# Norms of q and k refined by single-tensor reductions on VectorE in the macaron stages

**Profiler page.** One profiled execution on the slowest core, in us unless ns is written; L12 is line 12 of the kernel. 1 busy time (PEld: TensorE's weight loads), 2 busy tenths in 40 slices (PEclk: granted clock), 3 DMA queues, 4 the chain that ended last, 5 costly groups with the idle time before them and its releaser, 6 DMA issues. The chain is left out here.

```text
span 973.5 us, 28555 instructions; the slowest of 8 cores (964.6 to 973.5 us)
## 1 busy us (share of the span) xinstructions
PE 835.1 (86%) x9821; PEld 672.1 (69%) x9821; DVE 841.2 (86%) x2974; ACT 790.0 (81%) x2463; POOL 682.0 (70%) x823
## 2 busy tenths in 40 slices
PE   2799999999999999998667946899989998999885
PEld 1477877878777877877545634677767777777665
DVE  6899999999999999997258857899999999999961
ACT  3489999999999999999437834798889889988971
POOL 4788888888888888785410008788888888885650
PEclk9999999999999999999868987899999999999995
DMA  7421322332323332312000017212523233231110
GB/s 202 112 79 51 93 76 73 94 70 77 86 61 94 85 84 73 84 44 51 1 17 1 2 33 190 55 51 68 138 56 102 64 105 89 56 90 53 34 31 6
DMA packets 52682, 68.84 MB, mean 71 GB/s; under 512 B 16829, under 2 KB 37178, under 8 KB 52538
## 3 DMA queue, kind: packets, MB, share of 16 engines
q1 hardware_dynamic: 52538, 67.01, 26.6%
HBM read 35.34 MB, written 0.20 MB: 37 GB/s over the span
## 5 line engine op out<-in xcount | busy, mean ns | idle before, releaser
L639 ACT ACTIVATE f_pr<-f_pr,f_mn 128x96 f32<-128x96 f32 x672 | 244.5, 369 | 17.2 <-DVE f_mn L746 15.3
L548 POOL TENSOR_TENSOR f_qk<-f_qk,f_swap 128x512 f32<-128x512 f32 x168 | 214.3, 1281 | 23.3 <-DVE f_swap L712 23.3
L746 DVE CUSTOM_DVE_ANT_0 f_pr<-f_psS,mask,f_norms 128x96 f32<-128x96 f32 x672 | 176.2, 311 | 3.4 <-PE f_psS L837 2.4
L558 POOL TENSOR_TENSOR f_pr<-f_pr,f_rden 128x384 f32<-128x384 f32 x168 | 136.0, 827 | 36.9 <-DVE f_rden L752 36.7
L817 PE MATMUL f_psQ<-w_high,f_xs_high 128*128 128x512 f32 x252 | 124.1, 492 | 29.8 <-DVE f_swap L712 15.0
L639 ACT ACTIVATION_READ_ACCUMULATOR f_pr<-f_pr,f_mn 128x1 f32 x672 | 130.0, 193 | 0.0
L708 DVE TENSOR_TENSOR f_qk<-f_psQ,f_tabs 128x512 f32<-128x512 f32 x168 | 115.1, 685 | 9.1 <-ACT f_sq L618 8.9
L554 POOL TENSOR_TENSOR f_qk<-f_qk,f_norms 128x512 f32<-128x512 f32 x84 | 87.6, 1043 | 46.8 <-DVE f_norms L738 45.0
L712 DVE TENSOR_TENSOR f_swap<-f_psQ,f_tabs 128x512 f32<-128x512 f32 x168 | 114.6, 682 | 3.3 <-POOL f_qk L548 0.6
L618 ACT ACTIVATE f_sq<-f_psQ 128x512 f32<-128x512 f32 x168 | 96.9, 587 | 18.8 <-PE f_psQ L817 16.3
L845 PE MATMUL f_psTP<-eye,f_pr 128*96 128x128 f32 x672 | 104.9, 279 | 6.3 <-ACT f_prT L646 4.3
(11 more groups left out here) (131 smaller groups left out, 1861.6 us busy)
## 6 DMA issues: line engine op xcount, KB each, us to landing
f_v_half<-f_v SPq DMA_DIRECT2D x42, 384.0 KB, 5.0
f_v_half<-f_v SPq DMA_DIRECT2D x42, 256.0 KB, 3.7
f_wstage<-in_L_ffn_Wqkv SPq DMA_DIRECT2D x24, 384.0 KB, 5.3
f_wstage<-in_L_ffn_Wqkv SPq DMA_DIRECT2D x15, 512.0 KB, 6.4
f_wo<-in_L_ffn_Wo SPq DMA_DIRECT2D x12, 512.0 KB, 5.9
f_w<-in_L_ffn_W SPq DMA_DIRECT2D x12, 341.0 KB
f_v_half<-f_v SPq DMA_DIRECT2D x30, 128.0 KB, 2.7
f_qk<-in_L_ffn_Wqkv SPq DMA_DIRECT2D x6, 256.0 KB, 8.5
```

Of the source, the lines that this page charges most:

```text
L548: nc.gpsimd.tensor_tensor(chunk, chunk, swap[:, k % 2, :], ALU.add).then_inc(rot_ready, 1)
L558: nc.gpsimd.tensor_tensor(group, group, rden[:, 4 * k:4 * k + 4].unsqueeze(2).broadcast_to([P, 4, KEYS]), ALU.mult).then_inc(p_ready, 1)
L639: last = nc.scalar.activation(pr[:, hd, :], pr[:, hd, :], ACT.Exp, scale=-1.0, bias=mn[:, hd:hd + 1], accum_out=row_sum[:, hd:hd + 1])
L746: last = nc.vector.tensor_tensor_reduce(pr[:, hd, :], S[e][:, k % SU * KEYS:(k % SU + 1) * KEYS], const["mask"][:, int(t == 0), :], norms[ ...
```

**Starting point.**

| what | value |
|---|---|
| time, median of 3 runs | 974.74 us (970.88 to 976.43) |
| span of the profiled execution | 973.5 us |
| busy over the span: TensorE, VectorE, ScalarE, GpSimd | 86%, 86%, 81%, 70% |
| VectorE sum of squares, L722, 128x512, f1 | 668 ns between 40 and 450 us, 663 ns over the run |
| VectorE reciprocal, L752, 128x8, f1 | 197 ns |
| ScalarE logarithm, exponential, 128x32, f1 (L622, L624) | 223, 231 ns |
| ScalarE logarithm, exponential, 128x16, f2 (L622, L624) | 211, 218 ns |
| VectorE norm step in f2, 128x16 (L727, L732, L735, L738) | 387, 174, 175, 606 ns |

**Reference program.**

```python
def l2norm(t):
    return t / jnp.maximum(jnp.linalg.norm(t, axis=-1, keepdims=True), 1e-12)

def attn_layer(x, Wqkv, qs, ksc, Wo):          # 16 heads of 64
    q, k, v = jnp.split(x @ Wqkv, 3, -1)       # then split into heads
    q = l2norm(q) * qs
    k = l2norm(k) * ksc
    q = q * cos * scale + rotate_half(q) * sin * scale
    inv = 1.0 / scale
    k = k * cos * inv + rotate_half(k) * sin * inv
    out = local_attention(q, k, v)             # windows of 32, softmax
    return out @ Wo

x = x + 0.5 * macaron(_layernorm(x))
x = x + alibi_attention(_layernorm(x))
x = x + 0.5 * macaron(_layernorm(x))
```

**Modification.** The sum of squares is scaled in the Square itself. The lower bound is a maximum over a pair (the sum, a constant) instead of a scale and maximum with constants. ScalarE writes the exponential three times beside the bounded sum (`cube`), and one copy of it times -3. A product over the four entries gives s·r·r·r, and a sum over (s·r·r·r, -3r) gives -2 times the refined norm. The rotary tables and the mask take up the factor -2.

```diff
-MASKED = 1e24 * QK_SCALE * 2 ** 10
+MASKED = -0.5e24 * QK_SCALE * 2 ** 10
...
-    scale, inv = scale * f(-QK_SCALE * R_UP), inv * f(R_UP)
+    scale, inv = scale * f(0.5 * QK_SCALE * R_UP), inv * f(-0.5 * R_UP)
...
-        ss, ssm, ln_ss, root, step_a, step_b = [sb(n, [P, 2, HEADS]) for n in (
-            "ss", "ssm", "ln_ss", "root", "step_a", "step_b")]
+        ss, cube, last_two = sb("ss", [P, 2, HEADS, 2]), sb("cube", [P, 2, HEADS, 4]), sb("last_two", [P, 2, HEADS, 2])
+        ln_ss = sb("ln_ss", [P, 2, HEADS])
...
-                    nc.scalar.activation(sq[:, k % 2, :], QKV[(k + 1) % 2][:, :], ACT.Square).then_inc(sq_ready, 1)
+                    nc.scalar.activation(sq[:, k % 2, :], QKV[(k + 1) % 2][:, :], ACT.Square,
+                                         scale=R_UP).then_inc(sq_ready, 1)
...
-                    nc.scalar.activation(ln_ss[:, n, :], ssm[:, n, :], ACT.Ln).then_inc(ln_ss_ready, 1)
+                    nc.scalar.activation(ln_ss[:, n, :], cube[:, n, :, 0], ACT.Ln).then_inc(ln_ss_ready, 1)
                     act.wait_ge(ln_ss_ready, at)
-                    nc.scalar.activation(root[:, n, :], ln_ss[:, n, :], ACT.Exp, scale=-0.5).then_inc(root_ready, 1)
+                    need(act, norm_ready, at - 1)
+                    nc.scalar.activation(cube[:, n, :, 1:4], ln_ss[:, n, :].unsqueeze(3).broadcast_to(
+                        [P, NH, HEADS, 3]), ACT.Exp, scale=-0.5).then_inc(root_ready, 1)
+                    act.wait_ge(root_ready, 2 * at - 1)
+                    nc.scalar.activation(last_two[:, n, :, 1], cube[:, n, :, 1], ACT.Copy,
+                                         scale=-3.0).then_inc(root_ready, 1)
...
+            nc.vector.memset(ss[:, :, :, 1], 1e-24 * SQ_UP)
...
-                    nc.vector.tensor_reduce(ss[:, k // 2, 8 * (k % 2):8 * (k % 2) + 8], heads8(sq[:, k % 2, :]), AX,
+                    nc.vector.tensor_reduce(ss[:, k // 2, 8 * (k % 2):8 * (k % 2) + 8, 0], heads8(sq[:, k % 2, :]), AX,
...
-                    nc.vector.tensor_scalar(ssm[:, n, :], ss[:, n, :], SQ_UP, 1e-24 * SQ_UP, ALU.mult,
-                                            ALU.max).then_inc(ssm_ready, 1)
+                    nc.vector.tensor_reduce(cube[:, n, :, 0], ss[:, n, :, :], AX, ALU.max).then_inc(ssm_ready, 1)
                 elif part == "newton":
-                    n, at = slice(NH * k, NH * k + NH), 2 * (NORMS * g + k)
-                    dve.wait_ge(root_ready, NORMS * g + k + 1)
-                    nc.vector.scalar_tensor_tensor(out=step_a[:, n, :], in0=root[:, n, :], scalar=-0.5, in1=ssm[:, n, :],
-                                                   op0=ALU.mult, op1=ALU.mult).then_inc(step_ready, 1)
-                    dve.wait_ge(step_ready, at + 1)
-                    nc.vector.tensor_tensor(step_b[:, n, :], step_a[:, n, :], root[:, n, :],
-                                            ALU.mult).then_inc(step_ready, 1)
-                    dve.wait_ge(step_ready, at + 2)
-                    nc.vector.scalar_tensor_tensor(out=norms[:, t, n, :], in0=step_b[:, n, :], scalar=1.5,
-                                                   in1=root[:, n, :], op0=ALU.add, op1=ALU.mult).then_inc(norm_ready, 1)
+                    n, at = slice(NH * k, NH * k + NH), NORMS * g + k + 1
+                    dve.wait_ge(root_ready, 2 * at)
+                    nc.vector.tensor_reduce(last_two[:, n, :, 0], cube[:, n, :, :], AX, ALU.mult).then_inc(step_ready, 1)
+                    dve.wait_ge(step_ready, at)
+                    nc.vector.tensor_reduce(norms[:, t, n, :], last_two[:, n, :, :], AX, ALU.add).then_inc(norm_ready, 1)
```

**Outcome.** The kernel now needs 1.5% less time.

The kernel takes 958.32 us (median of 4 runs, 957.44 to 960.05) against 972.81 us before (4 runs, 970.86 to 976.43). The ratio is 0.9847, with a 95% interval of 0.982 to 0.9873: 1.5% faster.

A forecast was written before the change was run, and what follows sets the result against it. VectorE was taken to set the pace in both macaron stages (busy 412 of 430 and 347 of 390 us). Savings of 11 us and 13 us gave 974.7 - 24 = 951 us, range 935 to 965.

The forecast's parts named there:

- how long the waits were and what the reductions would take: First-stage norm step on VectorE: 1584 ns removed, 760 added per tile; second stage: 1342 ns a half step, afterwards about 620.
- VectorE's saving: Norm steps: 0.82 us on each of 24 first-stage tiles, 20 us; 0.72 us times 36 in the second, 26 us.
- half of VectorE's saving reaches the end: First stage: TensorE and ScalarE stand only 15 to 22 us behind VectorE, so half counts, 11 us.
- ScalarE's addition: Threefold exponential about 0.1 us and copy 0.25; 20 us over both stages, in ScalarE's idle time (40 and 70 us).
- its rival: Longer ScalarE chain delays each tile's norms, ScalarE sets the pace: 20 us unhidden, 985 us; slower by over 0.5%: 0.05.
- half of VectorE's saving in the second stage: Second stage: waits between engines fill the rest, so about half of VectorE's 26 us reaches the end, 13 us.

**Why the prediction was right in the direction and the first stage, and wrong about the second.**

The forecast was 951 us, 24 us below the kernel before; 958.3 us was measured, against 972.8 us in the same comparison, 14.5 us less.

**Main cause of the gain.** In the first stage (24 tile steps) three of the four small norm instructions of VectorE, two that read two tensors from SBUF and the one that scales and bounds, stood waiting for GpSimd's instruction in flight. The four took 1584 ns per tile, of which their shortest durations make up 756 ns; the three reductions that read one tensor take 718 ns. With these waits gone the stage's period fell from 18.25 to 17.7 us and the stage ended 12.5 us earlier (490.3 to 477.8 us). That waits are dear there, and further short instructions aren't, was shown by adding instructions to the changed kernel. Two more reductions per tile, 208 ns each and never longer than 211, moved the end of the stage by 1.2 us; two products of two tensors, whose shortest took 180 and 190 ns but whose means were 354 and 413 ns, the longest 1746 ns, moved it by 7.8 us. By which way the old waits were paid is shown in part only. The products bring VectorE's time per tile back to within 99 ns of the kernel before, and yet only 4.9 of the 11.1 us that the change took off the 20 steady tile steps. VectorE's time is thus a part of the price. The rest is probably that the norms came late: GpSimd waited for them for 11.6 us between 60 and 420 us before and for 2.1 us after. No run separates the two.

The Trainium skill says the same on the page "SBUF — State Buffer", section "Who interferes with whom": a VectorE instruction with two SBUF inputs contends with a GpSimd instruction that reads SBUF, the port pair that both use is an exclusive lock, and the reduction never contends on trn2. The traces agree: a product of 1.05 us ended at 205.9 us, with the GpSimd addition beside it, and no added reduction took longer than 211 ns.

**Right: how long the waits were and what the reductions would take.** 760 ns per tile was estimated for the three reductions of the first stage and 620 ns for each of the two norm steps per tile of the second; 718 and 576 ns were measured. VectorE's saving was estimated at 46 us and its busy time fell by 43 us.

**Right in size, for the first stage: half of VectorE's saving reaches the end.** 11 us were forecast and 12.5 measured, out of 20.8 us saved. The reason given was that TensorE and ScalarE, busy for 397 and 390 us beside VectorE's 412, would soon set the pace; the even half was a guess. Part of what was lost is ScalarE's own addition, which the forecast had put at nothing.

**Wrong on the way there: ScalarE's addition was put into idle time.** Its size was right in the first stage (0.35 us per tile forecast; 800 against 454 ns measured for the whole of its norm step) and near in the second (0.32 forecast, 0.27 measured). But with VectorE relieved, ScalarE, TensorE and VectorE stood at 400 to 403 us busy of 430, and without the longer exponential and the copy the first stage ended 4.3 us earlier still, with a time of 954.2 us. So the first stage would have gained about 17 us if nothing had been put on ScalarE. Whether it was paid as ScalarE's busy time or as a later norm wasn't separated. The prediction named as its rival that the longer ScalarE chain delays the norms and ScalarE becomes the pace, with its whole 20 us unhidden and 985 us as the time. That was true in kind for 4.3 us in the first stage, and far off in size.

**Wrong: that half of VectorE's saving in the second stage, 13 of 26 us, would reach the end.** That was the step that failed. The stage's length fell by 1.3 us, within the spread of its cores, and 15 steady periods took 292.7 us where they had taken 292.9. With the change made in the second stage alone the kernel took 973.5 us against 973.8 (ratio 0.9982 to 1.0014). VectorE's share of busy time, 347 of 390 us, the largest of all, was read as the pace. It wasn't: the period is set by a loop once round the engines, from the rotary products through the output projection, the layer norm's statistics, GpSimd's three small instructions, TensorE's feed-forward parts and the scores to the exponentials and the next rotary products. This stage has three tiles in a layer where the first has four; whether that is why it goes by the loop wasn't tried. Of the norm's instructions only the first, the bound, is in it, at 0.17 us before and 0.18 after; those that finish the norms aren't. Taking one GpSimd instruction of 0.24 us out of that loop shortened the period to 19.26 us and the stage by 3.3 us, where 27.6 us less of VectorE's time did next to nothing. VectorE's freed time turned into waits: 10.3 us for GpSimd's rotary addition where it had been 0.6, and 11.5 us for the feed-forward matmuls. In the tile that was looked at, the old wait was even one for the very same GpSimd instruction: VectorE stood inside the norm instruction until it ended, 1.15 us, and now waits 0.53 us for it before the second product that follows.

The time came out inside the range of 935 to 965 us by luck in part. The sum had two halves, 11 and 13 us. The first was paid in full and a little over, the second hardly at all, and the range was wide enough to bear the loss of either.

**What to carry to other kernels.**

A small two-tensor instruction of VectorE cost here what GpSimd had in flight, not what it computes: look for means of 0.4 to 0.6 us with a minimum near 0.18, and try a form that reads one tensor. Before counting such a saving, look at each stage's chain over one period and ask whether the instruction is in it; the engine with the highest busy share need not be in a loop that sets the period, and a wait inside an instruction may be one that a semaphore imposes anyway a little later. Where the other engines stand within some per cent of the one relieved, work that is moved onto them isn't free: here 4.3 of 7.7 us were paid.

**What was not expected of the hardware.**

The three periods of a layer in the second stage (19.2, 19.65 and 19.7 us) come again within 0.06 us from layer to layer and from kernel to kernel, on the two cores that were read, but for the shortened loop and for the one distance of 21.0 us in the kernel changed in the second stage alone. Yet the whole second stage varies between 380.5 and 390.5 us among the cores of the kernels before and after, which run the same instructions with the same period. The scatter lies in its beginning and its end.

The end goes with the granted clock of TensorE. From the addition of the sixteenth of the 18 tile steps to the start of the stage's last instruction, the 48 cores of the six kernels whose loop wasn't shortened took:

| granted clock of that stretch | us | cores |
|---|---|---|
| 0.86 to 0.88 | 44.8 to 45.0 | 8 |
| 0.83 to 0.84 | 45.8 to 46.1 | 15 |
| 0.80 to 0.81 | 47.4 to 47.6 | 14 |
| 0.74 to 0.77 | 48.7 to 48.8 | 3 |
| 0.71 to 0.73 | 49.6 to 50.1 | 8 |

On core 7 of the kernel before, the granted clock was 1.00 until 942 us and 0.50 from 950 us on, the lower of its two levels, and the sixteen matmuls of an output projection took 3.79 us there where they take 2.04 us at 919 us. What the engine did before the clock fell: between 938 and 942 us it was busy for 2.3 of 4 us. The beginning, from the layer-norm statistics to the first such addition, varies from 41.4 to 48.7 us and doesn't follow the clock in this way; its cause is open.

Near the end the chain of the kernel before has 4.20 us of "issue" on core 7, time in which nothing that the chain shows was waited for, and the chain of the changed kernel has 4.41 us at 917.61. The timeline shows what it was: GpSimd waited for a reciprocal of VectorE, which began only at 937.69 us (921.78 in the changed kernel). Before and after:

```profile
937.97 1.61 POOL L558 TENSOR_TENSOR f_pr<-f_pr,f_rden 128x384 f32<-128x384 f32 x2 [4.23 <-DVE f_rden L752]
```

```profile
922.06 1.61 POOL L558 TENSOR_TENSOR f_pr<-f_pr,f_rden 128x384 f32<-128x384 f32 x2 [4.45 <-DVE f_rden L753]
```

The scatter makes the time of the slowest core a poor judge of effects of 3 us and less, and the end of the first stage or a period a good one. The kernel with two more reductions in the first stage is the example: 4.4 us longer by its time, of which the stage that was changed shows 1.2. In its profiled execution the stretch at the end of the second stage took 49.6 us (median of the cores), where it took 46.0 in the changed kernel.
